# First transfers on two queues, one ScalarE square and one eviction pair in another order, and one VectorE subtraction ahead of a scan in two token steps

## The chip, the cores and the metric

The kernel runs on one Trainium2 chip, on all eight of its cores, with one launch. Each core has a TensorE (matmuls and transposes), a VectorE, a ScalarE and a GpSimd, and a SyncE that only starts DMA transfers. The metric is the device time of the slowest core in microseconds (us), as a median of several runs.

## The reference, cut to what matters

One transformer block over `x` of shape (4, 1024, 256). Its attention is a memory network that is trained while it reads: per head and per chunk of 64 tokens, the gradient of a two-layer MLP's loss is taken, two linear scans run over the chunks, and the scanned weights answer the queries.

```python
kv = ss @ w_kv;  keys, values = split(kv)            # ss = rmsnorm(x) * store_norm_g
pred = silu(keys @ mem_w0) @ mem_w1                  # chunk loss: mean((pred - values)**2) * lr
grads = grad(loss)(mem_w0, mem_w1)                   # one per head and chunk
momentum = scan(mom_gate, -grads);  updates = scan(1 - decay, momentum)
vals = silu(q @ (mem_w0 + updates0)) @ (mem_w1 + updates1)
out = (rmsnorm(vals) * (mh_gamma + 1) * gate) @ w_combine
x = layernorm(x + out)
x = layernorm(x + fp4_ffn(x))                        # gate, up and down, quantised in blocks of 16
```

## The kernel before

Two cores share a sequence of the batch. Each core reads a window of 1024 + 64 tokens (`xw`, tiles of 128 tokens), of which the last 512 tokens are its own. Work goes in steps `n` of one token tile times one half of the eight heads (`hg`, four heads, 512 columns). Steps 0 to 7 (`N0` is 8) are for the tokens ahead of its own: there the gradients are only summed. Steps 8 to 15 are for its own tokens: there the scans run on VectorE (`scan`, lines 997 and 1010), GpSimd adds the memory weights (line 433), and the retrieval of the step before runs beside them. The feed-forward part (lines 1380, 1549, 1559) ends the program, and some of its token tiles are normalised and quantised inside steps 11, 13 and 15 (`X_AT`, generator `ffn_tokens`).

There is no scheduler. The program is written out by hand as one instruction stream per engine, each in its own order, and the streams meet at semaphores only. A transfer is an instruction of SyncE's stream (`sp.dma_start`), and its landing raises a semaphore by 16.

What the start does, in the order of dependence:

- SyncE issues, one behind the other: `keys_raw[0]` in two halves (w_kv's first key columns, 2 x 256 KB, line 324), `sg` (the gain, line 325), window tile 0 (128 KB, line 315), `mem_w0` (64 KB, line 327), window tiles 1 to 3 (384 KB), `rg` and four small gate weights (lines 329, 331), `values_raw[0]` (512 KB, line 320), `mem_w1`, window tiles 4 to 8, the second key and value halves, and the rest.
- TensorE turns the first keys (`turned_keys`, line 1188), ScalarE copies them out (line 502), TensorE multiplies them by `mem_w0` (`hidden_weights`, line 1195, which waits for `w0_in`), and ScalarE evicts the two products (line 507).
- ScalarE squares window tile 0 (`token_squares(0)`, line 485), GpSimd takes the root (`token_scale`, lines 377 and 379), VectorE normalises (line 770), TensorE turns the tile (line 1183), and ScalarE and VectorE write it as a high and a low part (`first_columns`, line 498; `first_columns_low`, line 800).
- Then TensorE runs `keys(0)` and `h1(0)`, 12 matmuls of line 1233 into 512 columns, some transposes that keep its clock up, the turning of window tiles 1 to 3 (which waits for their own squares and roots) and `values(0)`, 6 more matmuls of line 1233. `values(0)` waits for `v_low`: VectorE makes the high part of the first values (line 783), normalises tiles 1 to 3 (line 770) and makes the low part (line 789).

In steps 8 to 15, VectorE's stream has four scan quarters, `scan(n, hg, pair, (chunk,))`. Each is two instructions of line 997 (momentum, which reads the banks that TensorE's `weight_grads` filled and raises `dve_m`) and two of line 1010 (updates, which raise `dve_u`). Among them stand the retrieval's parts for step n - 1: `retrieve_norm` (line 896), `retrieve_low` (line 901: the low part of the turned values, for which TensorE's `combine`, line 1351, waits in its last third) and `residual` (line 910). In steps 11 and 13 three instructions of the token tile (lines 947, 950, 953) also stand there. TensorE's `h1(n + 1)` writes bank 0, which scan quarter (pair 1, chunk 0) reads, so it has its own wait:

```python
if n >= N0 + 2:
    pe.wait_ge(dve_m, 8 * (n - N0) - 10)
```

Of the kernel before, what the change touches and what calls it, by code (L numbers as in the profile page):

```python
# [14 lines left out]
P = 128  # L15
# [4 lines left out]
H, DH, C = 8, 128, 64  # L20
DI = H * DH
SHIFT = C - 1
T = S // P
OWN = T // PARTS
PRE = T - OWN
# [20 lines left out]
def titans_attention_then_fp4_ffn(nc, window, own, store_g, retrieve_g, w_kv, w_q, w_step, w_mom, w_decay, w_gate,  # L46
                                  w_combine, mh_gamma, mem_w0, mem_w1, ff_gate, ff_up, ff_down, out):
    ctx = ExitStack()
    with ctx:
# [11 lines left out]
        LAST = STEPS - 1  # L61
# [24 lines left out]
        w01 = sb("w01", 2 * DH)  # L86
# [224 lines left out]

        @block.sync
        def _(sp):
            def window_in(g, t0, t1):
                sp.dma_start(xw[:, t0:t1, :], window[t0 * P:t1 * P, :].rearrange("(t p) d -> p t d", p=P)).then_inc(x_in[g], 16)

            in_rows = w_kv.rearrange("(k p) n -> p k n", p=P)

            def values_in(hg):
                sp.dma_start(values_raw[hg],  # L320
                             in_rows[:, :, DI + hg * GW:DI + (hg + 1) * GW]).then_inc(v_in[hg], 16)

            for k in range(KD):
                sp.dma_start(keys_raw[0][:, k, :], in_rows[:, k, 0:GW]).then_inc(k_in[k], 16)
            sp.dma_start(sg[:, :], store_g).then_inc(sg_in, 16)
            window_in(0, 0, 1)
            sp.dma_start(w01[:, 0:DH], mem_w0).then_inc(w0_in, 16)
            window_in(1, 1, PRE)
            sp.dma_start(rg[:, :], retrieve_g).then_inc(small_in, 16)
            for j, w in enumerate((w_mom, w_decay, w_step, w_gate)):  # L330
                sp.dma_start(wsm_v[:, :, j, :], w.rearrange("(k p) h -> p k h", p=P)).then_inc(small_in, 16)
            values_in(0)
            sp.dma_start(w01[:, DH:2 * DH], mem_w1).then_inc(w1_in, 16)
            window_in(2, PRE, T)
            sp.dma_start(xw[0:YB - S, T, :], window[S:YB, :]).then_inc(x_in[2], 16)
            sp.dma_start(keys_raw[1], in_rows[:, :, GW:2 * GW]).then_inc(k_last_in, 16)
            values_in(1)
            sp.dma_start(gam[:, :], mh_gamma).then_inc(gam_in, 16)
            full = (MT - 1) * P
            for raw, w, arrived in ((rawg, ff_gate, ff_in[0]), (rawu, ff_up, ff_in[1])):  # L340
                sp.dma_start(raw[:, 0:MT - 1, :], w[0:full, :].rearrange("(m p) d -> p m d", p=P)).then_inc(arrived, 16)
                sp.dma_start(raw[0:LASTM, MT - 1, :], w[full:I_FF, :]).then_inc(arrived, 16)
            sp.dma_start(rawd, ff_down.rearrange("(k p) n -> p k n", p=P)).then_inc(ff_in[2], 16)
            sp.dma_start(comb_v, w_combine.rearrange("(h p) n -> p h n", p=P)).then_inc(c_in, 16)
            sp.dma_start(wq_v, w_q.rearrange("(k p) n -> p k n", p=P)).then_inc(q_in, 16)

            sp.wait_ge(prep_pe, HG * KD)
            sp.wait_ge(k_low, HG * KD)
            sp.dma_start(x1_v, own.rearrange("(t p) d -> p t d", p=P)).then_inc(own_in, 16)

            for t in range(OWN):
                sp.wait_ge(f_out, t + 1)
                sp.dma_start(out[t * P:(t + 1) * P, :], x1_v[:, t, :]).then_inc(stored, 16)
            sp.wait_ge(stored, 16 * OWN)
# [116 lines left out]

        @block.scalar
        def _(act):

            act.wait_ge(const_set, 2)
            nc.scalar.activation(vss[:, 0:1], neghalf[:, 0:1], ACT.Silu)

            def token_squares(g):
                act.wait_ge(x_in[g], 32 if g == 2 else 16)
                act.wait_ge(const_set, CONSTS)  # L480
                for t in range(*XGROUPS[g]):
                    rows = tile_rows(t)
                    if t >= SQUARES:
                        act.wait_ge(sq_done, t - SQUARES + 1)
                    nc.scalar.activation(squares[0:rows, t % SQUARES, :], xw[0:rows, t, :], ACT.Square, scale=D ** -0.5,
                                         accum_out=ssq[0:rows, t:t + 1]).then_inc(sq_done, 1)
# [8 lines left out]
            def first_columns():  # L495

                act.wait_ge(yt_done, 1)
                nc.scalar.activation(cur_v[0][0], bank[4][:, 0:KD * P].rearrange("p (k n) -> p k n", k=KD), ACT.Copy).then_inc(cur_high, 1)

            def turned_keys(hg, k):  # L500
                act.wait_ge(prep_pe, hg * KD + k + 1)
                nc.scalar.activation(wkT_v[:, k, hg * HPG:(hg + 1) * HPG, :],
                                     prep_bank[hg][k][:, :].rearrange("p (h n) -> p h n", h=HPG), ACT.Copy).then_inc(wkT_set, 1)

            def hidden_weights(hg, k):
                act.wait_ge(wkm_pe, hg * KD + k + 1)
                nc.scalar.activation(wkm_v[0][:, k, hg * GW:(hg + 1) * GW], prep_bank[hg][k][:, :], ACT.Copy,
                                     scale=sg[:, k:k + 1]).then_inc(wkm_high, 1)

            turned_keys(0, 0)  # L510
            turned_keys(0, 1)
            token_squares(0)
            act.wait_ge(sg_in, 16)
            hidden_weights(0, 0)
            first_columns()
            hidden_weights(0, 1)
            token_squares(1)

            act.wait_ge(cur_low, 1)
# [241 lines left out]
        def _(dve):  # L761
# [137 lines left out]
            def retrieve_low(r):  # L899
                dve.wait_ge(act_vT, r + 1)  # L900
                nc.vector.tensor_tensor(vT[1][:, :], b_T[:, :], vT[0][:, :].bitcast(F32), ALU.subtract).then_inc(dve_vlow, 1)
# [54 lines left out]
            def go(work, steps=QOPS):  # L956
                for _ in range(steps):
                    next(work, None)
# [123 lines left out]
            for n in range(N0, STEPS):  # L1082
                r = n - N0
                hg = group_of(n)
                output_gradient(n)
                tokens = ffn_tokens(X_AT[n]) if n in X_AT else iter(())
                go(tokens, LN_OPS + 1 + 4)
                if n in QUANTISED_AT:
                    go(quantise_weights(QUANTISED_AT[n]))
                if r == 0:  # L1090
                    dve.wait_ge(act_mid, 4)
                hidden_gradient(n)
                if n < LAST:
                    slope_part(n + 1)
                if r >= 1:
                    retrieve_squares(r - 1)
                scan(n, hg, 0, (0,))
                if r >= 1:
                    retrieve_norm(r - 1)
                if n < LAST:  # L1100
                    go(tokens)
                scan(n, hg, 0, (1,))
                if r >= 1:
                    retrieve_low(r - 1)
                scan(n, hg, 1, (0,))
                if r >= 1:
                    residual(r - 1)
                scan(n, hg, 1, (1,))
# [542 lines left out]
```

## Time and profile before

| | |
|---|---|
| Median of 3 runs | 297.03 us (296.75 to 297.6) |
| The profiled execution's own time | 296.9 us |
| Its span on the slowest core (first to last instruction) | 295.1 us |
| Spans of the eight cores | 293.1 to 295.1 us |
| TensorE busy on the slowest core | 275.4 us (93%) |
| VectorE busy | 233.4 us (79%) |
| ScalarE, GpSimd busy | 128.4 us (44%), 106.9 us (36%) |

The profile is of one execution. The time of a run is some 1.8 us longer than the span of its slowest core (296.9 against 295.1). The slowest core is named core 5; the rows are of core 5 unless a group says otherwise. A row of the timeline has the start, the busy time, the engine, the line, the operation with its tiles, and in brackets how long the engine sat idle before it and what ended that. PE is TensorE's matmul side, PEld its weight load, DVE is VectorE, ACT ScalarE, POOL GpSimd, SPq SyncE's issuing of transfers.

### The profile page before, as it was taken

The numbers are of one execution on the slowest core, as the hardware profiler recorded it, in microseconds if no ns is written. First come the engines' busy times: TensorE is split into PE (matmuls) and PEld (weight loads), VectorE is DVE, ScalarE is ACT, GpSimd is POOL, SyncE is SP. The second block draws the span as 40 slices with busy tenths as digits, with TensorE's granted clock in tenths as the row PEclk, the third lists the DMA queues.
The fourth block names the chain that finished last, engine by engine and source line by source line (L and its number), as shares of the span: only waits on it lengthen the run. The fifth ranks groups of instructions, "written<-read, shape, count | busy, mean of one in ns | idle before, by whom it ended". The sixth has DMA issues, their size and how long they took to land.

```text
span 295.1 us, 5455 instructions; the slowest of 8 cores (293.1 to 295.1 us)
## 1 busy us (share of the span) xinstructions
PE 275.4 (93%) x2057; PEld 239.6 (81%) x2057; DVE 233.4 (79%) x518; ACT 128.4 (44%) x322; POOL 106.9 (36%) x135
## 2 busy tenths in 40 slices
PE   7989989999999999989999999999899998898973
PEld 6778879988998999769899988989789876576661
DVE  2467998779759782898879798987939779899983
ACT  4566365684466143334352525335253332533420
POOL 3460955225415201062607435452425444110112
PEclk9999999999999999999999999999999999999999
DMA  5899300000000000000000000000000000000001
GB/s 153 206 321 302 114 18 1 2 0 2 0 2 0 0 3 1 2 0 2 0 2 1 2 0 2 0 0 2 3 0 2 0 3 0 0 3 0 0 18 53
DMA packets 8249, 9.03 MB, mean 31 GB/s; under 512 B 1888, under 2 KB 6688, under 8 KB 8224
## 3 DMA queue, kind: packets, MB, share of 16 engines
q1 hardware_dynamic: 8224, 8.69, 10.1%
q8 instruction: 16, 0.26, 0.4%
q14 instruction: 9, 0.07, 0.1%
HBM read 8.17 MB, written 0.52 MB: 29 GB/s over the span
## 4 chain that ended last, share of the span: by engine, by line
PE 61%; DVE 27%; issue 5%; DMA 3%; SPq 2%; ACT 1%; POOL 1%; POOLq 0%; DVEq 0%
PE bank L1233 17%; PE bank L1296 9%; PE bank L1260 5%; PE bank L1266 4%; PE bank L1272 4%; PE bank L1363 4%; PE bank L1329 4%; PE bank L1317 4%; DMA W<-L_attn_w_kv 3%; PE bank L1351 3%; PE bank L1337 2%; PE bank L1309 2%; DVE U L1010 2%; DVE yT L950 1%; DVE h_max L933 1%
## 5 line engine op out<-in xcount | busy, mean ns | idle before, releaser
L433 POOL TENSOR_TENSOR W<-U,w 128x512 f32<-128x512 f32 x32 | 41.3, 1291 | 36.1 <-DVE U L1010 36.0
L1010 DVE SCALAR_TENSOR_TENSOR U<-U,gates,mom 128x256 f32<-128x256 f32 x64 | 31.9, 538 | 0.0
L1233 PE MATMUL bank<-wkv_high,cur_high 128*128 128x512 f32 x64 | 28.1, 439 | 0.9 <-DVE wkv_low L789 0.4
L997 DVE SCALAR_TENSOR_TENSOR mom<-mom,gates,bank 128x256 f32<-128x256 f32 x64 | 27.6, 473 | 1.5 <-PE bank L1363 1.5
L1233 PE MATMUL bank<-wkv_high,cur_low 128*128 128x512 f32 x64 | 25.3, 395 | 0.0
L1233 PE MATMUL bank<-wkv_low,cur_high 128*128 128x512 f32 x64 | 25.2, 395 | 0.0
L413 POOL TENSOR_TENSOR vrs<-vss,neghalf 128x4 f32<-128x4 f32 x8 | 8.3, 1037 | 44.4 <-DVE vss L892 44.4
L397 POOL CAST cur_high<-yT 128x256 fp32r<-128x256 f32 x11 | 6.0, 545 | 41.0 <-PE bank L1233 28.3
L1380 PE MATMUL bank<-wgu,raw_gate 128*128 128x320 f32 (+1 forms) x64 | 20.5, 462 | 0.0
L1266 PE MATMUL bank<-w,turned 128*128 128x128 f32 x128 | 17.3, 278 | 0.0
L1272 PE MATMUL bank<-w1T,turned 128*128 128x128 f32 x128 | 17.3, 278 | 0.0
L873 DVE TENSOR_TENSOR dp<-bank,lrg 128x512 f32<-128x512 f32 x16 | 11.0, 688 | 7.7 <-PE bank L1266 7.7
L1266 PEld LDWEIGHTS bank<-w,turned 128*128 128x128 f32 x128 | 16.1, 191 | 1.1 <-ACT turned L632 0.3
L1030 DVE SCALAR_TENSOR_TENSOR dh<-dsl,bank 128x512 f32<-128x512 f32 x12 | 8.2, 687 | 10.7 <-PE bank L1272 10.7
L1317 PE MATMUL bank<-yT,wq 128*128 128x128 f32 x128 | 16.3, 280 | 0.0
L1380 PEld LDWEIGHTS bank<-wgu,raw_gate 128*128 128x128 f32 x64 | 11.5, 190 | 5.7 <-issue 0.3
L587 ACT ACTIVATE qT<-bank 128x512 f32<-128x512 f32 x8 | 4.8, 600 | 26.0 <-PE bank L1317 26.0
L1329 PE MATMUL bank<-qT,W 128*128 128x64 f32 x128 | 15.4, 272 | 0.7 <-POOL W L433 0.7
L662 ACT ACTIVATE turned<-bank 128x512 f32<-128x512 f32 x8 | 4.8, 600 | 25.8 <-PE bank L1260 25.8
L1329 PEld LDWEIGHTS bank<-qT,W 128*128 128x128 f32 x128 | 15.1, 192 | 1.0 <-POOL W L433 0.9
L1272 PEld LDWEIGHTS bank<-w1T,turned 128*128 128x128 f32 x128 | 15.7, 192 | 0.1
L1317 PEld LDWEIGHTS bank<-yT,wq 128*128 128x128 f32 x128 | 14.9, 192 | 0.8
(200 smaller groups left out, 732.9 us busy)
## 6 DMA issues: line engine op xcount, KB each, us to landing
W<-L_attn_w_kv SPq DMA_DIRECT2D x2, 512.0 KB, 8.3
mom<-L_attn_w_combine SPq DMA_DIRECT2D x1, 1024.0 KB, 13.2
wq<-L_attn_w_q SPq DMA_DIRECT2D x1, 1024.0 KB, 14.5
raw_down<-L_ffn_w_down SPq DMA_DIRECT2D x1, 704.0 KB, 10.6
raw_gate<-L_ffn_w_gate SPq DMA_DIRECT2D x1, 640.0 KB, 8.1
raw_up<-L_ffn_w_up SPq DMA_DIRECT2D x1, 640.0 KB, 8.0
W<-L_attn_w_kv SPq DMA_DIRECT2D x2, 256.0 KB, 3.3
wgu<-window SPq DMA_DIRECT2D x1, 512.0 KB, 6.3
```

Source lines behind the costliest of these rows:

```text
L433: nc.gpsimd.tensor_tensor(W_v[:, h:h + 2, c, :], u, w01[:, None, :].broadcast_to([P, 2, 2 * DH]), ALU.add).then_inc(pool_W, 1)
L997: nc.vector.scalar_tensor_tensor(out=mom_v[:, h, :], in0=mom_v[:, h, :], scalar=gates_v[:, h, chunk:chunk + 1], in1=dW_bank[pair][c][:, e ...
L1010: nc.vector.scalar_tensor_tensor(out=u_new, in0=u_old, scalar=gates_v[:, H + h, chunk:chunk + 1], in1=mom_v[:, h, :], op0=ALU.mult, op1=AL ...
L1233: ins = mm(dst[:, :], cur_v[load % 2][x][:, k, :], w[y][:, k, c0:c0 + GW], start=(k == 0 and j == 0), stop=(stop and k == KD - 1 and j == ...
L1260: ins = tr(b_T[:, h * DH:(h + 1) * DH], src[:, h * DH:(h + 1) * DH], ident[:, :])
L1266: ins = mm(b_pred[:, hs], turned[:, hs], w01[:, DH:2 * DH], start=False, stop=(h == HPG - 1))
L1272: ins = mm(b_mix[:, hs], turned[:, hs], w1T[:, :], start=True, stop=True)
L1296: ins = mm(sum_bank[s][pair][:, (2 * e + layer) * DH:(2 * e + layer + 1) * DH], left[:, s, hs], right[:, hs], start=(i == 0 and layer == 0 ...
L1317: ins = mm(b_mix[:, h * DH:(h + 1) * DH], wq_v[:, k, c0:c0 + DH], yT_v[:, k, col:col + P], start=(k == 0), stop=(k == KD - 1))
L1329: ins = mm(b_x[:, q], W_v[:, hg * HPG + h, c, 0:DH], qT[hg][:, q], start=True, stop=True)
L1363: ins = mm(dW_bank[pair][c][:, (2 * e + layer) * DH:(2 * e + layer + 1) * DH], left[r, hs], right[r, hs], start=True, stop=True)
L1380: ins = mm(dst[:, 0:c1 - c0], xT[j][:, k, :], wgu[:, k, part * I_FF + c0:part * I_FF + c1], start=(k == 0), stop=(k == KD - 1))
```

## The change

Three things are moved, and nothing is added to or taken from the arithmetic.

- Transfers: window tile 0, `sg`, window tiles 1 to 3 and `mem_w0` are issued by ScalarE as its first four instructions. SyncE's stream keeps the rest, and `values_raw[0]` now stands right behind the two key halves.
- ScalarE at the start: `token_squares(0)` stands ahead of the two copies of the turned keys, and `hidden_weights(0, 1)` ahead of `first_columns`.
- VectorE in steps 11 and 13: `retrieve_low` stands between the token tile's instructions and scan quarter (pair 0, chunk 1), no longer behind that quarter.

```diff
@@ sync
             for k in range(KD):
                 sp.dma_start(keys_raw[0][:, k, :], in_rows[:, k, 0:GW]).then_inc(k_in[k], 16)
-            sp.dma_start(sg[:, :], store_g).then_inc(sg_in, 16)
-            window_in(0, 0, 1)
-            sp.dma_start(w01[:, 0:DH], mem_w0).then_inc(w0_in, 16)
-            window_in(1, 1, PRE)
+            values_in(0)
             sp.dma_start(rg[:, :], retrieve_g).then_inc(small_in, 16)
...
-            values_in(0)
             sp.dma_start(w01[:, DH:2 * DH], mem_w1).then_inc(w1_in, 16)
...
@@ scalar
+            window_in(0, 0, 1)
+            act.dma_start(sg[:, :], store_g).then_inc(sg_in, 16)
+            window_in(1, 1, PRE)
+            act.dma_start(w01[:, 0:DH], mem_w0).then_inc(w0_in, 16)
...
+            token_squares(0)
             turned_keys(0, 0)
             turned_keys(0, 1)
-            token_squares(0)
             act.wait_ge(sg_in, 16)
             hidden_weights(0, 0)
+            hidden_weights(0, 1)
             first_columns()
-            hidden_weights(0, 1)
             token_squares(1)
@@ vector, steps 8 to 15
-                if n < LAST:
+                if n in X_AT and n < LAST:
                     go(tokens)
+                    retrieve_low(r - 1)
                 scan(n, hg, 0, (1,))
-                if r >= 1:
+                if r >= 1 and not (n in X_AT and n < LAST):
                     retrieve_low(r - 1)
```

ScalarE's stream at the start of the program, before (the row `wd,ssq<-wgu` is a square of a window tile, `U<-bank` a copy of turned keys, `wkm_high<-bank` an evicted product with mem_w0):

```order
L472 UNCONDITIONAL_BRANCH
L476 ACT_TABLE_LOAD
L476 ACTIVATE vss<-neghalf 128x1
L502 ACTIVATE U<-bank 128x512 x2
L485 ACTIVATE wd,ssq<-wgu 128x256
L507 ACTIVATE wkm_high<-bank,sg 128x512
L498 ACTIVATE cur_high<-bank 128x256
L507 ACTIVATE wkm_high<-bank,sg 128x512
L485 ACTIVATE wd,ssq<-wgu 128x256 x3
```

ScalarE's stream at the same place, now (line numbers are the changed kernel's):

```order
L465 UNCONDITIONAL_BRANCH
L468 DMA wgu<-window 128x256
L471 DMA sg<-L_attn_store_norm_g 128x2
L468 DMA wgu<-window 128x3x256
L473 DMA w<-L_attn_mem_w 128x128
L476 ACT_TABLE_LOAD
L476 ACTIVATE vss<-neghalf 128x1
L485 ACTIVATE wd,ssq<-wgu 128x256
L502 ACTIVATE U<-bank 128x512 x2
L507 ACTIVATE wkm_high<-bank,sg 128x512 x2
L498 ACTIVATE cur_high<-bank 128x256
L485 ACTIVATE wd,ssq<-wgu 128x256 x3
```

Four transfers stand ahead of everything, the first square moved up past the two copies, and the second eviction past the first columns.

SyncE's stream at the start, before:

```order
L324 DMA W<-L_attn_w_kv 128x512 x2
L325 DMA sg<-L_attn_store_norm_g 128x2
L315 DMA wgu<-window 128x256
L327 DMA w<-L_attn_mem_w 128x128
L315 DMA wgu<-window 128x3x256
L329 DMA rg<-L_attn_retrieve_norm_g 128x2
L331 DMA wsm<-L_attn_w_mom 128x2x8
L331 DMA wsm<-L_attn_w_decay 128x2x8
L331 DMA wsm<-L_attn_w_step 128x2x8
L331 DMA wsm<-L_attn_w_gate 128x2x8
L320 DMA W<-L_attn_w_kv 128x2x512
```

SyncE's stream at the same place, now:

```order
L321 DMA W<-L_attn_w_kv 128x512 x2
L317 DMA W<-L_attn_w_kv 128x2x512
L323 DMA rg<-L_attn_retrieve_norm_g 128x2
L325 DMA wsm<-L_attn_w_mom 128x2x8
L325 DMA wsm<-L_attn_w_decay 128x2x8
```

The values' transfer (`W<-L_attn_w_kv 128x2x512`) moved from the twelfth place to the third.

VectorE's stream in step 11, where before and now differ (`vT_low` is `retrieve_low`, `mom` and `U` are a scan quarter, `raw_gate` the token tile); step 13 has the same piece again:

```order
 L950 SCALAR_TENSOR_TENSOR raw_gate<-qm,raw_gate 128x256
 L953 TENSOR_TENSOR raw_gate<-raw_gate,x_scale 128x256
-L997 SCALAR_TENSOR_TENSOR mom<-mom,gates,bank 128x256 x2
-L1010 SCALAR_TENSOR_TENSOR U<-U,gates,mom 128x256 x2
-L901 TENSOR_TENSOR vT_low<-bank,vT_high 128x512
+L901 TENSOR_TENSOR vT_low<-bank,vT_high 128x512
+L997 SCALAR_TENSOR_TENSOR mom<-mom,gates,bank 128x256 x2
+L1010 SCALAR_TENSOR_TENSOR U<-U,gates,mom 128x256 x2
 L997 SCALAR_TENSOR_TENSOR mom<-mom,gates,bank 128x256 x2
 L1010 SCALAR_TENSOR_TENSOR U<-U,gates,mom 128x256 x2
```

The subtraction moved up past one scan quarter; the quarter behind it (pair 1, chunk 0) has the same instructions ahead of it as before.

## Rows read from the trace of the kernel before

**Rows 1.** The page's chain that ended last, by engine.

```profile
PE 61%; DVE 27%; issue 5%; DMA 3%; SPq 2%; ACT 1%; POOL 1%; POOLq 0%; DVEq 0%
```

**Rows 2.** Cores: span and granted TensorE clock of three cores.

```profile
core 1: 295.1 us, clock 0.994
...
core 5: 295.1 us, clock 0.998
...
core 7: 293.1 us, clock 0.996
```

**Rows 3.** Timeline of core 5: the start, up to values(0).

```profile
5.23 0.60 ACT L502 ACTIVATE U<-bank 128x512 f32<-128x512 f32 x1 [3.00 <-PE bank L1188]
...
7.26 2.13 PE L1195 MATMUL bank<-w,U 128*128 128x128 f32 x16 [0.36 <-DMA w<-L_attn_mem_w]
...
9.64 0.39 ACT L498 ACTIVATE cur_high<-bank 128x256 fp32r<-128x256 f32 x1 [0.36 <-PE bank L1183]
...
9.93 0.68 ACT L507 ACTIVATE wkm_high<-bank,sg 128x512 fp32r<-128x512 f32 x1
...
10.63 0.47 PE L1233 MATMUL bank<-wkv_high,cur_high 128*128 128x512 f32 x1 [0.37 <-DVE cur_low L800]
...
13.88 0.90 DVE L783 TENSOR_SCALAR wkv_high<-W,minus_sg 128x512 fp32r<-128x512 f32 x2 [2.08 <-DMA W<-L_attn_w_kv]
...
17.14 0.50 PE L1233 MATMUL bank<-wkv_high,cur_high 128*128 128x512 f32 x1 [0.37 <-DVE wkv_low L789]
```

**Rows 4.** Timeline of core 1: TensorE's start of hidden weights, keys(0) and values(0).

```profile
7.99 1.95 PE L1195 MATMUL bank<-w,U 128*128 128x128 f32 x16
...
12.06 0.47 PE L1233 MATMUL bank<-wkv_high,cur_high 128*128 128x512 f32 x1 [0.37 <-DVE cur_low L800]
...
17.29 0.50 PE L1233 MATMUL bank<-wkv_high,cur_high 128*128 128x512 f32 x1
```

**Rows 5.** Timeline of core 7: keys(0) and values(0) on TensorE.

```profile
10.33 0.47 PE L1233 MATMUL bank<-wkv_high,cur_high 128*128 128x512 f32 x1 [0.37 <-DVE cur_low L800]
...
15.30 0.48 PE L1233 MATMUL bank<-wkv_high,cur_high 128*128 128x512 f32 x1
```

**Rows 6.** Timeline of SyncE's issuing, core 5: first keys, mem_w0, first values.

```profile
0.72 0.85 SPq L324 DMA_DIRECT2D W<-L_attn_w_kv  x2
...
2.56 0.43 SPq L327 DMA_DIRECT2D w<-L_attn_mem_w  x1
...
6.04 0.47 SPq L320 DMA_DIRECT2D W<-L_attn_w_kv  x1
```

**Rows 7.** Stretches of core 5; the last columns are TensorE's clock, DMA share and GB/s.

```profile
2.00:10.00 8.00, 7.64 (x47) 7.24 (x46) 2.56 (x5) 2.85 (x9) 2.24 (x9) 1.00 0.80 191
4.00:5.00 1.00, 1.00 (x7) 1.00 (x6) 0.17 (x1) 0.00 (x0) 0.02 (x1) 1.00 0.34 89
7.00:8.00 1.00, 0.74 (x6) 0.74 (x6) 0.04 (x1) 0.08 (x1) 0.76 (x2) 1.00 0.87 121
```

**Rows 8.** Timeline of core 5, step 11 and the start of step 12.

```profile
174.26 0.60 ACT L615 ACTIVATE vT_high<-bank 128x512 fp32r<-128x512 f32 x1
...
175.17 0.86 DVE L997 SCALAR_TENSOR_TENSOR mom<-mom,gates,bank 128x256 f32<-128x256 f32 x2
...
176.75 0.68 DVE L901 TENSOR_TENSOR vT_low<-bank,vT_high 128x512 fp32r<-128x512 f32 x1
...
177.35 0.86 DVE L997 SCALAR_TENSOR_TENSOR mom<-mom,gates,bank 128x256 f32<-128x256 f32 x2
177.48 0.55 PEld L1351 LDWEIGHTS bank<-wc_high,vT_low 128*128 128x128 f32 x4 [1.16 <-DVE vT_low L901]
...
178.40 0.19 PEld L1233 LDWEIGHTS bank<-wkm_high,cur_high 128*128 128x128 f32 x1
```

**Rows 9.** Timeline of core 5, step 13 and the start of step 14.

```profile
211.20 0.86 DVE L997 SCALAR_TENSOR_TENSOR mom<-mom,gates,bank 128x256 f32<-128x256 f32 x2
211.34 0.53 PEld L1351 LDWEIGHTS bank<-wc_high,vT_low 128*128 128x128 f32 x4 [1.06 <-DVE vT_low L901]
...
212.24 0.19 PEld L1233 LDWEIGHTS bank<-wkm_high,cur_high 128*128 128x128 f32 x1
```

More of the change, by code:

```diff
@@ L313, in _ @@
         def _(sp):
-            def window_in(g, t0, t1):
-                sp.dma_start(xw[:, t0:t1, :], window[t0 * P:t1 * P, :].rearrange("(t p) d -> p t d", p=P)).then_inc(x_in[g], 16)
             in_rows = w_kv.rearrange("(k p) n -> p k n", p=P)
@@ L331, in _ @@
                 sp.dma_start(wsm_v[:, :, j, :], w.rearrange("(k p) h -> p k h", p=P)).then_inc(small_in, 16)
-            values_in(0)
             sp.dma_start(w01[:, DH:2 * DH], mem_w1).then_inc(w1_in, 16)
-            window_in(2, PRE, T)
+            sp.dma_start(xw[:, PRE:T, :], window[PRE * P:T * P, :].rearrange("(t p) d -> p t d", p=P)).then_inc(x_in[2], 16)
             sp.dma_start(xw[0:YB - S, T, :], window[S:YB, :]).then_inc(x_in[2], 16)
@@ L473, in _, with window_in @@
         def _(act):
+            def window_in(g, t0, t1):
+                act.dma_start(xw[:, t0:t1, :], window[t0 * P:t1 * P, :].rearrange("(t p) d -> p t d", p=P)).then_inc(x_in[g], 16)
+            window_in(0, 0, 1)
+            act.dma_start(sg[:, :], store_g).then_inc(sg_in, 16)
+            window_in(1, 1, PRE)
+            act.dma_start(w01[:, 0:DH], mem_w0).then_inc(w0_in, 16)
             act.wait_ge(const_set, 2)
```

## The prediction

> **What bounds the kernel now.** I read the chain of waits first: TensorE holds 61% of it, VectorE 27%, a transfer 3% [rows 1]. So after the start there is hardly a wait to win; what is left are single places. The list of cores tells which. The spans differ by 2 us [rows 2], and the timelines of cores 1, 5 and 7 say where from: values(0) starts at 17.29, 17.14 and 15.30 us [rows 3 to 5], and span minus that start is 277.8, 278.0 and 277.8 us. Behind values(0) every core takes the same time. **The start counts one for one, and it counts by the slowest core's values(0).** The profiled execution is 296.9 us with a span of 295.1; I add and subtract at the span and carry the difference to the median of 297.03.
>
> In core 5 two things hold the start. TensorE idles 0.36 us until mem_w0 lands at 7.26, and VectorE idles 2.08 us until the values land, at 13.8 [rows 3]. From keys(0) to values(0) core 5 needs 17.14 - 10.63 = 6.51 us; core 7, whose values came sooner, needs 15.30 - 10.33 = 4.97 [rows 5]. That 4.97 is what TensorE's own instructions take, so an early landing of the values is worth 6.51 - 4.97 = 1.54 us in core 5 but only 17.29 - 12.06 - 4.97 = 0.26 in core 1 [rows 4]. Core 1 is as slow for another reason: it starts late (hidden weights at 7.99, keys(0) at 12.06), with no wait for mem_w0.
>
> **The change, part by part.**
>
> Values earlier: their issue moves from 6.04 us [rows 6] to third on SyncE, right behind the two keys that take 0.85 us from 0.72, so to about 1.6. VectorE can use them once its hidden-weight parts are done, which in core 5 is 13.88 - 2.08 = 11.8 us. If the landing moves with the issue (13.8 - 4.4), it is at 9.4; up to 11.8 the whole wait of 2.08 is gone. Behind it stand the normalising of tiles 1 to 3 and the low part; core 7 shows this order without the wait, hence 4.97. Gain 1.54 us in core 5, 0.26 in core 1.
>
> ScalarE's order: hidden_weights(0, 1) now stands ahead of first_columns. Its input is ready when TensorE is through line 1195, 7.26 + 2.13 = 9.39; it takes 0.68, so first_columns starts near 10.0 in place of 9.64 [rows 3], a **loss of 0.37 us** for the low part on VectorE and keys(0). squares(1) comes about 0.2 us earlier, which nobody waits for. The first square moves ahead of the copies that start at 5.23 after 3.00 us of idling [rows 3]. It costs nothing in core 5: four issues of about 0.46 us push the table load from 0.72 to 2.6, it and the first activation end near 4.1, the square near 4.7, half a us ahead of 5.23. The cover is window tile 0's landing; if that comes after 5, each late us delays the copies and all behind them. In core 1 the square as such comes sooner: keys(0) there waited for tile 0's root (12.06 - 7.99 = 4.07 against 10.63 - 7.26 = 3.37 in core 5), so up to 0.7 comes back, less the 0.37.
>
> The landing of mem_w0 decides the sign. It is issued near 2.1 in place of 2.56 [rows 6], but as the last of ScalarE's four, behind 384 KB of window tiles that stood behind it, and beside a second queue that has keys and values (1 MB) ready from 1.6 on. Before, 704 KB had to come for mem_w0 to be there. I assume that both queues are served in turn, row by row. Then the window's 512 rows of 1 KB go beside the 512 rows of 2 KB of keys and values, and all 1600 KB (1.64 MB) come first. The rate is taken from the stretches: 191 GB/s over 2 to 10 us, with two thin ones, 89 GB/s in 4 to 5 (the engines had a share of 0.34) and 121 in 7 to 8, where the small gate weights pass [rows 7]. Both thin ones fall away with a second queue and with the small weights behind; the other six hold (8 x 191 - 89 - 121) / 6 = 220 GB/s. Then 1.64 MB take 7.4 us from about 1.9, and mem_w0 **lands at 9.3, not 7.26**. Bounds: 6.8 if it takes the same 4.7 us from issue as before (2.1 + 4.7, TensorE is ready at 6.9), and 12.4 if the last of the 16 engines lags as it did for the values, which landed at 13.8 though at the mean rate of 191 the bytes up to them were through by 10.4. I take 9.3: rows 7 show the engines busy 80% of this time, so the earlier end has no room in them.
>
> First as rows show it: all of the first 10 us run at a DMA share of 0.80 on one queue [rows 7], so there is little idle transfer time for a second queue to fill. The Trainium skill, DMA: Bandwidth & Descriptors, section "Issuing engines are not separate DMA queues", says the same as a rule: transfers started by different engines run on the same 16 DMA engines and interleave, and only issue time is saved. By that rule the 1.64 MB stand; if the queues instead added up, the 6.8 would. The rule speaks against this part of the change.
>
> The sum in core 5: keys(0) comes 3.37 us after mem_w0's landing (10.63 - 7.26), plus 0.37 for ScalarE's order, values(0) 4.97 later: 9.3 + 3.37 + 0.37 + 4.97 = 18.01 in place of 17.14, **+0.87 us**. Core 1 has the same transfers ahead of it and ends near the same.
>
> retrieve_low in steps 11 and 13: TensorE's weight load sat idle 1.16 and 1.06 us for it [rows 8, 9], 2.22 us that seem to be on the table. The subtraction needs ScalarE's vT_high, done at 174.86, and would start at 175.17 where the scan quarter now does, and end at 175.9; combine goes on at 176.3. But next comes h1, which waits until scan quarter (pair 1, chunk 0) has read bank 0. That quarter's line 997 starts at 177.35 and ends at 178.21, and since the subtraction and the quarter before it only change places, it still does. h1 started at 178.40; now it can at 178.25. In step 13 the same is 212.06 against 212.24. **Gain 0.15 + 0.14 = 0.29 us, not 2.22**: the wait for vT_low becomes a wait for dve_m. GpSimd's weight sums of the moved quarter come 0.7 us later and are used only by the next step's retrieval, over 4 us on.
>
> Everything: +0.87 - 0.29 = +0.58, 297.03 + 0.58 = **297.6 us**.
>
> **Rivals.** (a) mem_w0 later still, the slower side. The place is TensorE's wait ahead of line 1195; each us of landing beyond 9.3 is one us of time. It decides from 9.6 on (more than 0.9 us over the median), and at 12.4 it is 9.3's 297.6 + 3.1 = 300.7. For it: landings are set by the last of 16 engines, and the values' landing lagged 3.4 us behind the mean rate. Against it: mem_w0 itself and window tile 0 lagged by under 1 us. A middle, 10.5, gives 298.8. (b) mem_w0 lands as if alone, by 7.0, since the window and it are only 576 KB of their own queue. Core 5's values(0) is then at 6.9 + 8.71 = 15.6. Core 1 stands in the way: 7.99 + 3.37 + 0.37 + 4.97 = 16.7, against 17.29. The slowest core gains 0.6, with the 0.29 it is 296.1; with core 1's keys sooner too, 295.6. For it: 0.34 of share in 4 to 5 us; against it 0.80 overall. (c) Bytes are shared evenly between the queues. The second key half then needs about 1.05 MB and lands near 6.3, mem_w0 near 7; TensorE's turning and clock transposes (1.7 us) bring the hidden weights to 8.0: 8.0 + 8.71 = 16.7 in core 5, -0.43 - 0.29, so 296.3. (d) The token steps give all of 2.22, since h1's wait is not where I put it: 297.6 - 1.93 = 295.7. The rows say no, as 177.35 follows without a gap.
>
> **How the numbers follow.** The forecast with landings from 8.4 to 9.6: 0.33. (a): 0.34. (b): 0.18. (c): 0.10. (d): 0.05. A measurement here tells 0.3% (0.9 us) from no change. Slower by more is (a), 0.34 with a little of the forecast's top, 0.36. Faster by more is (b) in nine tenths of its cases and (d), and a part of (c): 0.24. The rest, 0.40, is within. The likeliest single time is 297.6. The range reaches from (b) and (c) at 295.7 to (a) with a landing at 11.2, 299.5; left out are the last of (a) and of (b), some 0.15.
>
> **What would show it.** In the changed kernel's profile: the idle time ahead of line 1195 by mem_w0 (0.36 us before; about 2.4 is forecast), the values' wait ahead of line 783 gone, 4.97 us from keys(0) to values(0) in all cores, first_columns right behind the second eviction, and in steps 11 and 13 no idle time ahead of the last third of line 1351 but a new one of about 1 us ahead of h1's line 1233, ended by the scan's line 997. Span minus the start of values(0) should be 277.5 in every core. The prediction is wrong if mem_w0 lands before 8 us, if window tile 0 lands after 5 and holds the copies, or if h1 starts at once.

## The result and the profile after

| | before | after |
|---|---|---|
| Median (4 runs each, same chip) | 296.89 us (296.69 to 297.6) | 301.24 us (301.11 to 301.3) |
| Ratio, 95% interval | | 1.0142 [1.0124, 1.0159] |
| Span of the slowest core, core 5 in both | 295.1 us | 299.4 us |
| Spans of the eight cores | 293.1 to 295.1 us | 296.7 to 299.4 us |

The change costs 4.35 us. The prediction was 297.6 us with a range up to 299.5, so it was wrong, and on the slower side. Some executions of any kernel here are far slower (317 to 334 us): the medians of the experiments count them in, their ratios leave them out, so where the two differ the ratio is the measure.

The page of the changed kernel gives the chain's shares by engine in its first row below, answering to [rows 1]. They hardly moved. The next rows are the two queues (packets, MB, share of 16 engines): q10 is ScalarE's.

```profile
q1 hardware_dynamic: 7392, 8.10, 9.6%
q10 hardware_dynamic: 832, 0.59, 0.7%
...
PE 63%; DVE 26%; issue 5%; DMA 3%; ACT 1%; POOL 1%; ACTq 0%; POOLq 0%; DVEq 0%
```

The chain in order of time (start, us, what) tells where it begins: with one transfer that is under way for nearly 9 us, and then TensorE on its product.

```profile
2.12 8.92 DMA w<-L_attn_mem_w
11.08 3.78 PE bank L1196 x16
```

Cores 1, 5 and 7, answering to [rows 2]:

```profile
core 1: 298.9 us, clock 0.998
...
core 5: 299.4 us, clock 0.996
...
core 7: 298.0 us, clock 0.993
```

The timeline of core 5 up to values(0), answering to [rows 3]. Lines of the changed kernel are numbered one higher for TensorE (1196 is 1195 of before).

```profile
4.54 1.11 PE L1189 MATMUL bank<-ident,W 128*128 128x128 f32 x4 [0.20 <-DMA W<-L_attn_w_kv]
4.62 2.30 SPq L325 DMA_DIRECT2D wsm<-L_attn_w_decay  x1
4.70 0.42 ACT L485 ACTIVATE wd<-wgu 128x256 f32<-128x256 f32 x1 [0.54 <-DMA wgu<-window]
...
7.03 1.11 PE L1189 MATMUL bank<-ident,W 128*128 128x128 f32 x4 [1.38 <-DMA W<-L_attn_w_kv]
7.52 0.88 DVE L773 TENSOR_SCALAR wkv_high<-W,sg 128x512 fp32r<-128x512 f32 x2 [7.52 <-DMA sg<-L_attn_store_norm_g]
...
7.94 1.06 PE L1389 MATMUL bank<-ident 128*128 128x128 f32 x4
...
11.08 3.78 PE L1196 MATMUL bank<-w,U 128*128 128x128 f32 x16 [2.08 <-DMA w<-L_attn_mem_w]
...
16.46 0.76 PE L1234 MATMUL bank<-wkv_high,cur_high 128*128 128x512 f32 x1
...
17.55 0.87 DVE L783 TENSOR_SCALAR wkv_high<-W,minus_sg 128x512 fp32r<-128x512 f32 x2
...
21.81 0.48 PE L1234 MATMUL bank<-wkv_high,cur_high 128*128 128x512 f32 x1
```

Four things are to be seen. values(0) starts at 21.81 instead of 17.14 us, 4.67 later. Line 783 no longer waits for the values. `mem_w0` (the tile `w` in the bracket of line 1196) lands at 11.08, and the second key half, for the transposes at 7.03, is late too. And the 16 matmuls of line 1196 take **3.78 us instead of 2.13**, close to half the pace. The transposes ahead of them, four in 1.11 us at 4.54 and again at 7.03, were already slow: four in a row take 0.66 us at full pace (core 1 of the kernel before).

The timelines of cores 1 and 7, the hidden weights and values(0), answering to [rows 4, 5]:

```profile
11.16 3.53 PE L1196 MATMUL bank<-w,U 128*128 128x128 f32 x16 [2.09 <-DMA w<-L_attn_mem_w]
...
21.27 0.48 PE L1234 MATMUL bank<-wkv_high,cur_high 128*128 128x512 f32 x1
```

```profile
9.78 3.78 PE L1196 MATMUL bank<-w,U 128*128 128x128 f32 x16 [0.83 <-DMA w<-L_attn_mem_w]
...
20.15 0.48 PE L1234 MATMUL bank<-wkv_high,cur_high 128*128 128x512 f32 x1
```

Span minus the start of values(0) is 277.59 in core 5, 277.63 in core 1 and 277.85 in core 7. The whole loss lies ahead of values(0); behind it the kernel got some 0.2 us faster.

The stretches of core 5 (the last columns are granted clock, DMA share and GB/s), answering to [rows 7]:

```profile
2.00:11.00 9.00, 5.42 (x23) 4.22 (x22) 2.47 (x5) 3.20 (x6) 2.70 (x9) 1.00 0.86 199
4.00:6.00 2.00, 1.45 (x6) 0.71 (x4) 0.00 (x0) 0.98 (x4) 0.00 (x0) 1.00 0.76 112
11.00:13.00 2.00, 1.92 (x9) 1.92 (x10) 0.00 (x0) 0.00 (x0) 0.00 (x0) 1.00 0.92 268
```

By 11.0 us 9.0 x 199 = 1.79 MB have moved, at 199 GB/s, where I had 1.64 MB at 220. The thin stretch did not fall away: it is 112 GB/s in 4 to 6 us, while SyncE is held for 2.30 us in the issue of a small gate weight. Core 5 is not typical in this. From 2 us to the landing of `mem_w0` (9.7 to 11.1 us) the eight cores moved data at 199 to 262 GB/s, the middle being 217, and 1.79 to 2.09 MB in all; in 4 to 6 us the other seven had 200 to 270 GB/s.

Step 11 on core 5, answering to [rows 8]:

```profile
179.80 0.68 DVE L901 TENSOR_TENSOR vT_low<-bank,vT_high 128x512 fp32r<-128x512 f32 x1
...
180.89 0.54 PEld L1352 LDWEIGHTS bank<-wc_high,vT_low 128*128 128x128 f32 x4
...
181.98 0.87 DVE L997 SCALAR_TENSOR_TENSOR mom<-mom,gates,bank 128x256 f32<-128x256 f32 x2
...
182.91 0.19 PEld L1234 LDWEIGHTS bank<-wkm_high,cur_high 128*128 128x128 f32 x1 [1.08 <-issue]
```

The last third of combine has no idle time any more (1.16 us before). The next h1 has 1.08 us, and starts 0.06 us after line 997 ends at 182.85.

### The profile page after: what moved, and what is told of

Read it like the earlier page. It is cut to its first block, busy times and chain, and to the rows that moved or that the text cites. A ratio compares the mean times of both kernels' runs of the same rounds, so it can differ in the third digit from the quotient of the medians.

```text
span 299.4 us, 5455 instructions; the slowest of 8 cores (296.7 to 299.4 us)
## 1 busy us (share of the span) xinstructions
PE 278.1 (93%) x2057; PEld 241.8 (81%) x2057; DVE 233.7 (78%) x518; ACT 128.2 (43%) x322; POOL 107.8 (36%) x135
## 4 chain that ended last, share of the span: by engine, by line
PE 63%; DVE 26%; issue 5%; DMA 3%; ACT 1%; POOL 1%; ACTq 0%; POOLq 0%; DVEq 0%
PE bank L1234 18%; PE bank L1297 9%; PE bank L1261 5%; PE bank L1318 5%; PE bank L1364 4%; PE bank L1267 4%; PE bank L1273 4%; PE bank L1330 3%; DMA w<-L_attn_mem_w 3%; PE bank L1352 2%; PE bank L1338 2%; PE bank L1310 2%; DVE U L1010 2%; DVE yT L950 1%; DVE h_max L933 1%
## 5 line engine op out<-in xcount | busy, mean ns | idle before, releaser
L1010 DVE SCALAR_TENSOR_TENSOR U<-U,gates,mom 128x256 f32<-128x256 f32 x64 | 32.7, 550 | 0.0
L1234 PE MATMUL bank<-wkm_high,cur_high 128*128 128x512 f32 x32 | 13.9, 434 | 2.0 <-issue 2.0
```

What stands on the lines that cost most here:

```text
L1010: nc.vector.scalar_tensor_tensor(out=u_new, in0=u_old, scalar=gates_v[:, H + h, chunk:chunk + 1], in1=mom_v[:, h, :], op0=ALU.mult, op1=AL ...
L1234: ins = mm(dst[:, :], cur_v[load % 2][x][:, k, :], w[y][:, k, c0:c0 + GW], start=(k == 0 and j == 0), stop=(stop and k == KD - 1 and j == ...
```

## The experiments

All times are medians, compared with the kernel before on the same chip (296.9 to 297.1 us). The experiments ran on three chips, so kernels are compared with each other by their ratios. "Slowest" means the latest values(0) of the eight cores in the profiled execution.

### The three parts, each alone

**e1** is the kernel after with ScalarE's and VectorE's orders put back; the transfers stay changed.

> Only the transfers are moved to two queues (ScalarE issues window tile 0, sg, window tiles 1 to 3, mem_w0; SyncE issues the values right behind the keys); ScalarE's and VectorE's order are those of the kernel before. Theory A, the transfers are the whole loss: about +4.7 us at values(0) on the slowest core, the time near 301.5, mem_w0 landing near 11 us. Theory B, the loss comes from ScalarE's new order, in which a square that waits for its tile holds the copies of the turned keys: then this kernel is within 1 us of 296.9.

Measured: 300.79 us, ratio 1.0139 [1.0119, 1.0159]. The slowest values(0) starts at 21.30, span minus that start is 277.7 to 277.8 in all cores. **The transfers are the whole loss**, within the noise of some 0.8 us that the two ratios have. Core 7's last transposes ahead of the wait, its hidden weights, and four of its stretches:

```profile
8.00 0.82 PE L1388 MATMUL bank<-ident 128*128 128x128 f32 x4
...
11.01 3.78 PE L1195 MATMUL bank<-w,U 128*128 128x128 f32 x16 [2.19 <-DMA w<-L_attn_mem_w]
```

```profile
8.20:8.40 0.20, 0.20 (x3) 0.20 (x2) 0.20 (x1) 0.20 (x1) 0.04 (x1) 0.57 1.22 336
...
8.00:9.00 1.00, 0.82 (x6) 0.42 (x4) 1.00 (x3) 0.80 (x3) 0.24 (x1) 0.61 1.00 313
9.00:11.00 2.00, 0.00 (x0) 0.00 (x0) 1.22 (x3) 0.19 (x2) 1.24 (x2) 0.50 1.06 237
11.00:13.00 2.00, 1.99 (x9) 1.99 (x10) 0.00 (x0) 0.00 (x0) 0.00 (x0) 0.50 1.05 256
```

The granted clock stands at 0.50, the lower of its two levels (1.2 GHz), while TensorE waits and while it then works. It fell there near 8.2 us, while the unused transposes ran and half a us before the wait for `mem_w0` began at 8.82. TensorE had been idle for 1.80 us ahead of the second key half (at 7.50).

**e2** is the kernel before with ScalarE's new order alone (first square ahead of the two copies, second eviction ahead of `first_columns`).

> Only ScalarE's order at the start is changed (first square ahead of the copies, second eviction ahead of first_columns), all transfers stay on SyncE. Theory A: +0.4 us from first_columns behind the second eviction, and up to 1.3 us more in a core where window tile 0 lands after the keys are turned (6.1 to 7.4 us against 5.2 in the kernel before), so 297.3 to 298.3. Theory B: near 301.

Measured: 297.66 us, ratio 1.0024 [1.0006, 1.0042]. A loss of 0.2%, which agrees with the 0.37 us that the prediction gave this part. A core pays more where window tile 0 lands after the keys are turned: the copies stand behind its square, and TensorE waited for them for 0.31, 0.31 and 0.86 us in cores 2, 5 and 6. In the slowest core, 4, the tile landed latest (7.75 us) but TensorE did not wait for the copies; what made it late was the second key half, there at 7.26 us.

**e3** is the kernel before with `retrieve_low` moved in steps 11 and 13, and nothing else.

> Only retrieve_low is moved ahead of the scan quarter in steps 11 and 13. Theory A, h1's wait for the scan takes over: -0.3 us, 296.6. Theory B, the 1.16 and 1.06 us of idle weight load come back whole: -2.2 us, 294.7.

Measured: 297.2 us, ratio 1.0000 [0.9985, 1.0016]. The time alone can't show 0.3 us, but the profile can: span minus values(0) is 277.57 to 277.79 us over the eight cores, against 277.76 to 278.03 before. So 0.2 us, and not 2.2.

### What in the transfers costs

**e4** puts `mem_w0` ahead of window tiles 1 to 3 in ScalarE's queue.

```diff
-            window_in(1, 1, PRE)
             act.dma_start(w01[:, 0:DH], mem_w0).then_inc(w0_in, 16)
+            window_in(1, 1, PRE)
```

> The changed kernel with mem_w0 issued by ScalarE ahead of window tiles 1 to 3, not behind them. Theory A, mem_w0 is late by what is served before it: 384 KB fewer ahead on its own queue and as many fewer rows of the values beside them, so it lands with the second key half near 7 us, hidden weights start near 8.5, and of the 4.3 us about 3 to 4 come back: 297 to 298. Theory C, a second queue is slow in itself: mem_w0 still lands near 10 and the time stays over 300.

Measured: 299.24 us, ratio 1.0074 [1.0058, 1.0091]: 2.0 us come back, fewer than expected. `mem_w0` landed at 8.1 to 9.4 us, not near 7. In five of eight cores TensorE no longer waits for it, but it still starts the hidden weights at 8.1 to 9.7 us instead of 6.3 to 8.0, since the keys are late as well (the first transposes start at 4.5 to 7.0 us, 4.1 to 5.9 before). That the keys now share the engines with the first window tile is my reading of it; no run tests it alone. Core 5:

```profile
6.59 1.97 PE L1189 MATMUL bank<-ident,W 128*128 128x128 f32 x8 [2.25 <-DMA W<-L_attn_w_kv]
...
9.21 2.04 PE L1196 MATMUL bank<-w,U 128*128 128x128 f32 x16
```

**e6** is the kernel after with `values_in(0)` back behind the small gate weights on SyncE.

> The kernel after the change with the load of the first value weights back behind the small norm and gate weights on SyncE's queue; the two queues stay. Theory A (what counts is the bytes of the first queue that compete with the second one, 512 KB of values among them): the first memory weight lands about 9.3 us instead of 11.0 and the time falls to 299.5 us, if TensorE doesn't then wait for the values. Theory B (the 1,024 pieces of 32 bytes of the small gate weights take the engines' time whatever their 32 KB; they now come earlier still, while the keys and the first window tile land): keys or memory weight no earlier, 10.5 us or later, and 301 us or more.

Measured: 299.24 us, ratio 1.0071 [1.0056, 1.0086]: again 2.0 us. `mem_w0` now lands 5.5 to 7.4 us after its issue (7.6 to 9.0 in the kernel after), at 7.6 to 9.5 us. Theory A. The values stood in its way although they are in the other queue. The hidden weights stay slow, though: in four of the cores that no longer wait for `mem_w0` they take 2.96 to 3.50 us. Core 5, with the eight transposes of the keys ahead of them:

```profile
4.95 1.97 PE L1189 MATMUL bank<-ident,W 128*128 128x128 f32 x8 [0.61 <-DMA W<-L_attn_w_kv]
...
7.67 3.50 PE L1196 MATMUL bank<-w,U 128*128 128x128 f32 x16
```

**e7** is the kernel after with `rg` and the four gate weights moved behind `mem_w1` and the rest of the window.

> The kernel after the change with the small retrieval norm and the four gate weights (32 KB in 1,024 pieces of 32 bytes) moved behind the rest of the window on SyncE's queue. Theory B (these small pieces fill the transfer engines in 4.5 to 7 us, where the data rate was 66 to 140 GB/s, and hold up the second half of the keys and the memory weight): keys' second half lands by 6 us instead of 7.0, the memory weight at 9 to 9.5 instead of 11.0, time 298.5 to 299.5 us. Theory A (bytes only): 32 KB fewer ahead is 0.15 us, so 301 us.

Measured: 302.76 us, ratio 1.0177 [1.0156, 1.0197]. Neither theory had it slower; by the ratios it is 1.0 us over the kernel after. Core 5's stretches, and of core 3, the slowest, one stretch and one issue of SyncE:

```profile
2.00:11.00 9.00, 5.42 (x23) 4.22 (x22) 2.47 (x5) 3.20 (x6) 2.68 (x9) 1.00 0.94 256
4.00:6.00 2.00, 0.34 (x2) 0.00 (x0) 0.00 (x0) 0.17 (x1) 0.00 (x0) 1.00 0.86 194
```

```profile
4.00:6.00 2.00, 1.45 (x6) 0.71 (x4) 0.00 (x0) 0.80 (x4) 0.00 (x0) 1.00 0.65 98
```

```profile
4.54 2.71 SPq L325 DMA_DIRECT2D wgu<-window  x1
```

Core 5 alone would say that theory B was right on the rate: 194 GB/s instead of 112 in 4 to 6 us, 256 instead of 199 overall. The eight cores say less. Over 2 to 11 us the middle rate rose from 219 to 247 GB/s, but in 4 to 6 us it did not rise (200 to 270 in seven cores of the kernel after, 98 to 294 in the eight of e7), and core 3 had its thinnest stretch, and SyncE held for 2.71 us on window tiles, with the small pieces still behind. What made the thin stretches is open. What the edit did to the order is plain: `mem_w1` and window tiles 4 to 8 (640 KB) go out from 2.1 us on, the window at 2.6 instead of 6.6 to 8.7, and `mem_w0` lands at 10.9 to 13.4 us. In all eight cores 2.2 to 2.4 MB had moved by then, in core 2 at 252 GB/s and in core 3 at 199: about all that stands in both queues up to the end of the window (2.3 MB). **A small transfer at the end of the second queue waits for what the first queue issues meanwhile.**

### Late, or slow?

**e9** has one queue again. It is the kernel before with `mem_w0` moved behind the small gate weights, which makes TensorE wait for it without a second queue.

```diff
-            sp.dma_start(w01[:, 0:DH], mem_w0).then_inc(w0_in, 16)
             window_in(1, 1, PRE)
...
+            sp.dma_start(w01[:, 0:DH], mem_w0).then_inc(w0_in, 16)
             values_in(0)
```

> The kernel before the change, one queue, with one line moved: the first memory weight is issued behind window tiles 1 to 3 and the small norm and gate weights, some 420 KB and 2.9 us of issuing later. This makes TensorE wait for it with no second queue anywhere. Theory (the loss is the landing of this transfer, counted one for one, and then the half pace of the hidden weights behind the idle time): the weight lands 9.0 to 9.5 us instead of 6.5 to 7.3, TensorE sits idle 1.5 to 2.3 us ahead of the hidden weights, these take 3.5 to 3.8 us instead of 2.05, and the time is 300.5 us (299.5 to 301.2). Rival 1 (the half pace belongs to the second queue's traffic): 2.05 us as before and 299 us. Rival 2 (a late weight is hidden by the first tile's statistics): 297.5 us or less.

Measured: 300.81 us, ratio 1.0118 [1.0092, 1.0145]. The theory. The weight lands at 8.7 to 10.4 us, six of eight cores take 3.45 to 3.79 us for the hidden weights. So neither the wait nor the half pace needs two queues. The slowest core, core 3, and its stretches:

```profile
10.39 3.79 PE L1195 MATMUL bank<-w,U 128*128 128x128 f32 x16 [1.80 <-DMA w<-L_attn_mem_w]
```

```profile
9.00:11.00 2.00, 0.61 (x3) 0.61 (x4) 1.05 (x3) 0.00 (x1) 1.26 (x2) 0.50 0.80 127
11.00:13.00 2.00, 2.00 (x11) 2.00 (x11) 0.00 (x0) 0.44 (x1) 0.00 (x0) 0.50 0.83 155
```

**e10** is e9 with 14 unused transposes instead of 4 ahead of the wait.

```diff
-            keep_clock(unused, 4)
+            keep_clock(unused, 14)
             pe.wait_ge(w0_in, 16)
```

> The kernel of the run before it (one queue, first memory weight late) with 14 unused transposes instead of 4 ahead of the wait for that weight. Theory (half pace comes from idle time just before): the 16 matmuls of the hidden weights take 2.0 to 2.4 us again, the landing is the same, and the time is 1.2 to 1.6 us under that run. Rival (it doesn't): the same time, or up to 0.5 us more.

Measured: 298.95 us, ratio 1.0078 [1.0051, 1.0104], 1.86 us under e9 by the medians, **1.2 us by the ratios**, whose intervals overlap. The rows are clearer than the times: the hidden weights take 1.95 to 2.05 us in all eight cores, and the slowest values(0) starts at 18.50 instead of 20.70 us. Core 6, the timeline and one stretch:

```profile
9.97 2.05 PE L1195 MATMUL bank<-w,U 128*128 128x128 f32 x16 [2.49 <-DMA w<-L_attn_mem_w]
```

```profile
9.00:11.00 2.00, 1.03 (x9) 1.03 (x10) 0.00 (x0) 0.00 (x0) 0.00 (x0) 1.00 0.80 177
```

Here TensorE idled 2.49 us right before and still ran at full pace. So my wording, idle time *just* before, was too narrow: what it had done earlier counts too.

**e5** is the same edit on the kernel after.

> The kernel after the change with 14 instead of 4 unused transposes on TensorE between the turned keys and the wait for the first memory weight, so that TensorE works through the 2.1 us in which it sat idle before the hidden weights in core 5. Theory A (the hidden weights ran at half pace because TensorE had just been idle): the transfer lands as late as before, about 11 us, but the 16 matmuls of the hidden weights take 2.0 to 2.2 us instead of 3.5 to 3.8, values(0) begins about 1.6 us earlier in the slowest cores, and the time is 299.6 us (299 to 300.2). Theory B (the half pace has another cause, such as the chip as a whole or traffic on it): the 16 matmuls still take 3.5 us or more and the time is 301.2 us, or up to 0.9 more where the transfer lands early and the added transposes hold it up.

Measured: 300.35 us, ratio 1.0110 [1.0095, 1.0125]: 0.9 us back of the 1.6 expected. The hidden weights take 1.95 to 2.74 us, and none takes 3 or more. The rest was lost in the slowest core, core 3: its second key half came at 8.13, and the added transposes ran at the low pace until 12.03, 1.1 us past the landing of `mem_w0` (10.9). Padding by a fixed count is paid for where the keys come late and the transposes outlast the wait.

### Can either side be mended?

**e11** keeps two queues and combines e4, e6 and 8 unused transposes.

> The kernel after the change, still two queues, with the three things that gave time back alone put together: the first memory weight ahead of window tiles 1 to 3 on ScalarE's queue, the value weights behind the small gate weights on SyncE's, and 8 instead of 4 unused transposes. Theory A (all that is left is the second half of the keys, which shares the engines with the first window tile, plus a wait for the values in some cores): keys(0) at 12 to 13 us in the slowest core, 298.2 us (297.5 to 299). Theory B (the gains of the edits add: 2.0 + 2.0 + 0.9 us off 301.2): 296.5 us, level with one queue.

Measured: 299.3 us, ratio 1.0064 [1.0045, 1.0084], which is 298.8 us. Theory A. Together the three mends give no more than e4 or e6 alone: `mem_w0` is out of the way, no core waits for the values, and what is left are the keys, for which TensorE waits in every core (the second half is there at 7.3 us at the latest), and a pace of the hidden weights that is full in two cores only (1.95 us; 2.19 to 2.95 in the others).

**e8** and **e12** are one-queue kernels. Both have `retrieve_low` early and `values_in(0)` ahead of the small gate weights; e12 also has `mem_w0` ahead of window tile 0.

> The kernel before the change, all first transfers on one queue, with two things alone: the first value weights issued ahead of the small norm and gate weights, and the low part of the retrieval ahead of the scan in steps 11 and 13. Theory: with one queue the memory weight and the first window tiles stay ahead of everything, so keys(0) begins as before; values(0) no longer waits for its weights in the cores where it did, by up to 1.5 us, and the tail is 0.2 us shorter: 296.5 us (296.0 to 296.9). Rival: start is set by cores that didn't wait for the values; then 296.8 us or no change. If the issue order alone cost something (gate weights later for GpSimd), 297.5 us.

Measured: 296.81 us, ratio 0.9986 [0.9965, 1.0008], no difference that can be told. No core waits for the values any more (0.4 to 2.3 us in seven of eight cores before), and in the profiled execution the slowest values(0) starts at 16.18 instead of 17.29. But that execution was the fastest of seven; they reach from 295.66 to 297.73 us.

> The kernel before the change, one queue, with the first memory weight issued ahead of the first window tile, the value weights ahead of the small norm and gate weights, and the low part of the retrieval early in steps 11 and 13. Theory: the 0.2 to 0.7 us that TensorE waited for the memory weight in some cores go, the first window tile lands 0.3 us later under the hidden weights' time, no core waits for the values, and the tail is 0.2 us shorter: 296.3 us (295.8 to 296.8). Rival: the slowest core's start is set by chance in the landing of the second half of the keys, which no order on this queue changes: 296.8 us, no difference. If the first tile's later landing holds ScalarE and VectorE: 297.2 us.

Measured: 297.28 us, ratio 1.0010 [0.9991, 1.0029]. No difference that can be told, as the rival had it. In the profiled execution two cores get the first key half only near 5.8 us and their values(0) at 17.84 and 17.88, the other six from 15.35 to 17.06. In this execution the slowest of eight cores goes by one late landing of the keys, and what stands behind them in the queue did not mend that. No version here beats the kernel before.

## Why the prediction was wrong

**What bounds the kernel: right.** The start counts one for one. Span minus values(0) stays within 277.4 and 278.0 us in all eight cores of all fourteen kernels, while values(0) went from 14.7 to 23.6 us.

**Values early: right.** Line 783 waits in no core, and keys(0) to values(0) is 4.97 to 4.98 us in seven of eight. In core 5 it is 5.35, since its first matmuls are still slow (0.76 us for the first one, against 0.47).

**ScalarE's order: right in size**, 0.37 us forecast, and in e2 0.24% of 297, which is 0.7 us (0.2 to 1.2). The rows have it closer: where the hidden weights run at full pace, keys(0) starts 1.24 us after their end in the kernel before (core 5) and 1.60 us after it in the kernel after (core 0). The condition that window tile 0 lands by 5 us failed in six of eight cores (5.7 to 6.8 us; cores 5 and 1 had it at 4.7 and 5.0), but the later `mem_w0` covered it.

**The landing of mem_w0: the first term that was mis-sized.** I had 9.3 us; it was 11.08. The idea, that the bytes of both queues come first, held (in e7 best: one amount for all cores), and both of its inputs were off for core 5. The rate was 199 GB/s and not 220, since this core had a thin stretch after all (1.64 MB at 199 from 1.9 us is 10.1); in the middle of the eight cores it was 217, so 220 was a fair guess for a core, not for the slowest. And 1.79 MB came first, not 1.64 (0.15 MB more, 0.8 us). That input was too small in every core (1.79 to 2.09 MB). The Trainium skill, DMA: Bandwidth & Descriptors, section "Issuing engines are not separate DMA queues", says that transfers started by different engines interleave on the same 16 engines and that only issue time is saved; e6 and e7 agree, with 2.0 us less for 512 KB taken out of the other queue's way and 1.0 us more for 640 KB put into it. In core 5 not even issue time was saved: SyncE was held 1.99 and 2.30 us on two of the small gate weights (0.43 and 0.47 before).

The sign in "what would show it", idle time of 2.4 us ahead of line 1195, nearly came true (2.08) and says nothing. I had it from 6.9 to 9.3; it was from 9.00 to 11.08, because the second key half, which the sum left at its old time, came at 7.03 us.

**The pace of the hidden weights: the term that was missing.** The sum has "keys(0) comes 3.37 us after mem_w0's landing, plus 0.37". It was 16.46 - 11.08 = 5.38 us, 1.64 more. That 3.37 was read with TensorE at full pace, and the sum took the forecast wait for harmless idle time. e9 and e10 show on one queue that ten transposes give the pace back, with 1.2 us by the ratios. The wait for `mem_w0` is not the only cause. In core 7 of e1 and core 3 of e9 the granted clock fell to 0.50 at 8.2 and 8.1 us, about 0.5 us before that wait began, behind idle times of 1.80 and 2.31 us for the keys; in core 6 of e9 and core 6 of the kernel after it fell only at 10.0 and 11.6, in the middle of the hidden weights, behind waits of 1.99 and 3.32 us. In core 5 of the kernel after TensorE was slow from its first transposes on, with 1.38 us of idle time for the second key half among them, and was not fast before keys(0); in the kernel before it worked on almost without a pause and was fast at 7.26 us. In e6 four cores were slow without any wait for `mem_w0`. So the pace was gone before the wait for `mem_w0`, went after it, or had never come; in none of these cores did it go during the wait. Work in place of the wait brings it back (e10). How much of the loss is due to the late keys and how much to the late `mem_w0`, no run tells. The Trainium skill, TensorE: Matmul & The Clock Gate, section "Part 1: The HAM clock gate (the "warmup" mystery)", says it as a rule: the throttled clock is the default state and activity releases it. The trace agrees in e1 and e9, with 0.50 in the row of the stretch. In core 5 of the kernel after it can't be read there: the row for 11 to 13 us shows 1.00 beside the same 3.78 us. The column reads 1.00 over the first twelve transposes of every core too, which take 0.235 us each, the low pace (14 in 1.69 us in e10 is 0.12). It was 0.50 only in cores where TensorE had been fast before.

The terms for core 5 close: 1.78 (landing) + 1.64 (pace) + 0.38 (keys(0) to values(0)) - 0.08 (behind values(0)) = 3.72 us, and 295.7 + 3.7 = 299.4 is the span.

**Rival (a) is what happened**, in place and in sign: a later `mem_w0`, with a chance of 0.34. Its price was wrong, 1 us per us beyond 9.3. For 11.1 that gives 299.4 us, and 301.24 was measured. The reason given for it was the last of 16 engines lagging. What e6 and e7 show instead is that the landing moves with the bytes of the other queue; no run tests a lag, and none excludes it. The prediction held against it that `mem_w0` had lagged by under 1 us before. That was misread: by the prediction's own rate of 191 GB/s its 0.72 MB were through by 5.4 us (reckoned, as for the values, from 1.6), and it landed at 7.26, 1.8 us later. The same 1.8 us on 9.3 would have been 11.1. (And the values' 3.4 us on 9.3 are 12.7, not 12.4.) Rivals (b) and (c), with `mem_w0` at 7, are excluded by landings of 9.7 to 11.1 us.

**retrieve_low: right**, step for step. The wait for `vT_low` went and one of 1.08 us ahead of h1 came (0.99 in step 13), and h1 starts right behind line 997; 0.2 us were gained of the 0.29 forecast, and rival (d) is excluded by e3.

**Open:** why two of eight cores of the kernel after (0 and 4) ran the hidden weights at full pace behind idle times of 1.95 and 1.09 us (core 4 of e1 had nearly the same rows ahead, idle time 1.02 us, and took 3.63 instead of 2.05 us); what made the thin stretches and held SyncE's issues; and how the engines share between two queues in detail. Window tiles alone on ScalarE's queue, with `mem_w0` left on SyncE's, were not tried. A one-queue order in which the keys never land late was not found.

## What to carry to other kernels

Put the small transfer that the first product needs ahead of bulk, and give a second queue only what may be late: at its end a 64 KB load waited for 1.8 MB, most of it issued by another engine. Price new idle time in TensorE's start with more than its length: the product behind it may run at half pace, here up to 1.7 us more for 16 matmuls behind waits of 0.8 to 2.2 us. Where a wait can't be avoided, unused transposes buy the pace back, as long as they end before the data lands. Read a rate or a stretch in all cores before giving it a cause: the slowest core is the one with the odd rows.

## What the runs showed of the hardware that I had not expected

- 16 matmuls of 128 x 128 in f32 took 1.95 to 2.05 us at the full pace and 3.78 us at the low one, and something between where the pace changed on the way, by what TensorE had done before. The granted clock in the row may be 0.50 (e1 core 7, e9 core 3) or 1.00 (core 5 of the kernel after) for the same 3.78 us; durations are the surer sign, above all before the column has fallen once.
- In e7 the same 64 KB load landed at 10.9 us in one core and at 13.4 in another, and in all eight when 2.2 to 2.4 MB had moved: the bytes in both queues told the landing better than any time did.
- SyncE's issue of a small gate weight took 0.43 to 0.53 us in the kernel before and up to 2.37 us in the kernel after (core 6). It is not a matter of two queues or of small pieces alone: in core 3 of e9, on one queue, one took 2.00 us, and in core 3 of e7 a window transfer 2.71 us. An issue can be held, and what stands behind it goes out late.
- `sg` is 1 KB and second in ScalarE's queue, and VectorE had it at 7.52 us instead of 4.83. A small transfer isn't quick because it is small.
